# The four h transposes of an expert tile, one by one between the down products of the tile in front

## The chip, the cores and the metric

The kernel runs on one core of one Trainium2 chip. The metric is the device time of one execution in microseconds. A core has a tensor engine (TensorE, PE in the rows; its weight loads are PEld), a vector engine (VectorE, DVE), a scalar engine (ScalarE, ACT), GpSimd (POOL) and SyncE (SP), each with its own row of instructions; they meet by semaphores only.

## The reference

8,192 tokens of 256 numbers pass two layers, each on the normed input and added to it. The first layer is a gated product, the second a mixture of 8 experts of which each token takes two:

```python
x = x + _L0_attn_ref(_layernorm(x), W1, b1, W2, b2, W3, b3, A)
#   delta = softplus(xn @ W1.T + b1);  Bm = xn @ W2.T + b2;  Cm = xn @ W3.T + b3
#   y[b,l,d] = xn * delta * sum_n(Bm[n] * Cm[n])
x = x + _L0_ffn_ref(_layernorm(x), router, gating, up, down)
#   probs = softmax(xn @ router); weights, indices = top_k(probs, 2); weights = softmax(weights)
#   out = sum over the two experts e: weight_e * (silu(xn @ gating_e) * (xn @ up_e)) @ down_e
```
An expert's middle width is F = 512.

## The kernel before

The tokens are cut into 32 pairs of 128-token columns. A first stage computes layer one, routes each token and scatters its normed row to `sorted_rows` in memory, sorted by expert. The second stage takes the sorted rows in 135 tiles of 128 rows, each of one expert. A float32 product is made of three faster ones: each operand is split into a high and a low part (high x high, high x low, low x high), so every tile has a high and a low copy of its operands.

The first six pairs are handled in front of the tile loop. From then on one loop runs on each engine over the tiles, and the work of the remaining pairs is strewn into it: four tiles (`TURNS`) to a slot, and one part of a pair's work in each of the four. Iteration t of TensorE's loop (lines 1367 to 1390) holds, in this order:

- `transpose_h(t - 1)`: four 128x128 transposes of h into the PSUM bank `hbank`, line 1320,
- `down(t - 2)`: four products of the high h with the low down weights (line 1330), then four pairs of high x high (line 1334) and low x high (line 1335), all 256 columns wide, into `ybank`,
- if t mod 4 = 0, `products` of a pair (lines 1237 and 1241),
- `transpose_x(t + 2)`: two transposes, line 1296,
- if t mod 4 = 1 `ranking`, if 2 `second_transposes`, if 3 `logit` and `first_transposes`,
- `gate_up(t + 1)`: six products of 512 columns into the bank `gate`, six into `up` (lines 1311 to 1313).

I call an iteration's kind its t mod 4 as long as the pairs' work stands in it, and plain where none does (t = 104, 108, 110 to 112, 114 to 133).

ScalarE's loop has for each t, in this order: high h of t-1 (line 712, from `hbank`), the scaling of y of t-2 (line 727), high x of t+2 (line 702), the pair's work of that kind with its table loads (lines 796 and 811), and SiLU of t+1 (line 707, from `gate` into `h`). VectorE has fuse of t (line 1054, h times `up`), then low h of t-1 (line 1058), then low x of t+2 (line 1047), with the pair's work between them. GpSimd adds each scaled tile to the output in memory (line 532).

There is one `h`, one `hbank`, one `gate`, one `up`, one `ht` and one `ybank`. The order is written out by hand, and these semaphores hold it together: SiLU waits for the gate products of its tile and for `th_done` of the tile before it; fuse for SiLU and the up products; the h transposes for fuse (`h_done`) and for the low h of the tile before (`hl_done`); high h for the transposes (`th_done`) and for the down of the tile before (`down_done`); down for low h (`hl_done`), for y to be read (`y_ready`) and for its weights (`dhi_in`); the gate products for SiLU of the tile before (`act_done`) and low x of their own (`xl_done`).

Of the kernel before, what the change touches and what calls it, by code (L numbers as in the profile page):

```python
# [4 lines left out]
P = 128  # L5
# [10 lines left out]
FC = F // P  # L16
# [9 lines left out]
TILES = TOP_K * TOKENS // P + E - 1  # L26
# [15 lines left out]
def moe_program(nc, x_in, wz_in, bz_in, router_in, gate_up_in, down_in, out):  # L42
# [13 lines left out]
    def place(name, shape, dt):  # L56
        size = 1
        for s in shape[1:]:
            size *= s
        size *= 2 if dt == bf16 else 4  # L60
        t = nc.alloc_sbuf_tensor_at(name, shape, dt, offset=at[0])
        at[0] += -(-size // 32) * 32
        return t

    ident = place("ident", [P, P], f32)
# [24 lines left out]
    h = place("h", [P, F], f32)  # L90
# [77 lines left out]
    with ctx:  # L168
        def sem(name):
            return ctx.enter_context(nc.semaphore(name))  # L170
# [6 lines left out]
        hbank, xbank, ybank = hx[:, 0], hx[:, 1, 0:D], ybank2[:, 0:D]  # L177
# [115 lines left out]
        h_done = sem("h_done")  # L293
        th_done = sem("th_done")
        hh_done = sem("hh_done")
        hl_done = sem("hl_done")
# [18 lines left out]
        def need(eng, semaphore, value):  # L315
            if value > 0:
                eng.wait_ge(semaphore, value)
# [23 lines left out]
        def stages(s):  # L341

            return s + 2 in ALL_PAIRS, s + 1 in ALL_PAIRS, s in ALL_PAIRS, s - 1 in ALL_PAIRS, s - 2 in ALL_PAIRS
# [13 lines left out]
        with nc.Block() as block:  # L357
# [868 lines left out]
            def _(eng):  # L1226
                T = nc.tensor
# [4 lines left out]
                def products(s):  # L1232

                    eng.wait_ge(xt1_done, s + 1)
                    need(eng, z_free, s - 1 if s < FROM else s)
                    for c in range(G):
                        T.matmul(z_of(s)[:, c, 0:NZ], ones_row[:], bz[:], start=True, stop=False,
                                 skip_group_check=True)
                    for c in range(G):
                        for k in range(DC):  # L1240
                            last = T.matmul(z_of(s)[:, c, 0:NZ], xt_of(s)[:, c, k], wz[:, k], start=False,  # L1241
                                            stop=k == DC - 1, skip_group_check=True)
                    last.then_inc(z_done, 1)

                def ranking(s):
                    eng.wait_ge(chose, s - 1)
                    need(eng, counted, s - 2)
                    T.matmul(rank, upper[:], chosen[:], start=True, stop=False, skip_group_check=True)
                    T.matmul(rank[:, 1], ones[:], chosen[:, 0], start=False, stop=True, skip_group_check=True)
                    for c in range(G):  # L1250
                        last = T.matmul(total, ones[:], chosen[:, c], start=c == 0, stop=c == G - 1,
                                        skip_group_check=True)
                    last.then_inc(ranks, 1)

                def second_transposes(s):
                    eng.wait_ge(xn2, G * s)
                    if s < FROM:
                        need(eng, xt2_done, s - 1)
                    else:
                        eng.wait_ge(z_free, min(s + 1, PAIRS))  # L1260
                    p = s - 1
                    for c in range(G):
                        for k in range(DC):
                            last = T.transpose(x2_bank(s)[:, c, k], rows_of(p)[:, c, k * P:(k + 1) * P], ident[:])
                    last.then_inc(t2_done, 1)

                def logit(s):
                    eng.wait_ge(xt2_done, s)
                    need(eng, counted, s - 1)
                    for c in range(G):  # L1270
                        for k in range(DC):
                            last = T.matmul(lg[:, c], xt2_of(s)[:, c, k], router[:, k], start=k == 0, stop=k == DC - 1,  # L1272
                                            skip_group_check=True)
                    last.then_inc(logits, 1)

                def first_transposes(s):
                    eng.wait_ge(xn1, G * (s + 2))
                    if s < FROM:
                        need(eng, xt1_done, s + 1)
                    else:  # L1280
                        eng.wait_ge(xt2_done, s)
                    for c in range(G):
                        for k in range(DC):
                            last = T.transpose(x1_bank(s)[:, c, k], xn_of(s + 1)[:, c, k * P:(k + 1) * P], ident[:])  # L1284
                    last.then_inc(t1_done, 1)
# [6 lines left out]
                def transpose_x(k):  # L1292
                    eng.wait_ge(*loaded(k))
                    need(eng, xl_done, k)
                    for c in range(DC):
                        last = T.transpose(xbank[:, c * P:(c + 1) * P], xg[:, k % 2, c * P:(c + 1) * P], ident[:])  # L1296
                    last.then_inc(tx_done, 1)

                def expert_of(k):
                    if k % TURNS == 0:  # L1300
                        eng.wait_ge(tabled, table_slot(k))
                    return eng.value_load(table[0:1, 0, k:k + 1], min_val=0, max_val=E - 1)
# [10 lines left out]
                            last = T.matmul(bank, xg_t[:, k % 2, 1, c], hi[:, w], start=False, stop=c == DC - 1)  # L1313
                        last.then_inc(done, 1)

                def transpose_h(k):
                    need(eng, hl_done, k)
                    eng.wait_ge(h_done, k + 1)
                    for c in range(FC):
                        last = T.transpose(hbank[:, c * P:(c + 1) * P], h[:, c * P:(c + 1) * P], ident[:])  # L1320
                    last.then_inc(th_done, 1)

                def down(k, e):
                    lo = down_lo[:, bass.ds(e, 1), :].rearrange("p a n -> p (a n)")
                    hi = dhi[:, k % 2]
                    eng.wait_ge(hl_done, k + 1)
                    need(eng, y_ready, k)
                    for c in range(FC):
                        w = slice(c * D, (c + 1) * D)
                        T.matmul(ybank, ht[:, 0, c], lo[:, w], start=c == 0, stop=False, skip_group_check=True)  # L1330
                    eng.wait_ge(dhi_in[k % 2], 16 * (k // 2 + 1))
                    for c in range(FC):
                        w = slice(c * D, (c + 1) * D)
                        T.matmul(ybank, ht[:, 0, c], hi[:, w], start=False, stop=False, skip_group_check=True)  # L1334
                        last = T.matmul(ybank, ht[:, 1, c], hi[:, w], start=False, stop=c == FC - 1,  # L1335
                                        skip_group_check=True)
                    last.then_inc(down_done, 1)
# [29 lines left out]
                for t in range(TILES + 2):  # L1367
                    s, i = FROM + t // TURNS, t % TURNS
                    measures, enters, first, second, third = stages(s)
                    if t + 1 < TILES:  # L1370
                        experts[t + 1] = expert_of(t + 1)
                    if 1 <= t <= TILES:
                        transpose_h(t - 1)
                    if t >= 2:
                        down(t - 2, experts[t - 2])
                    if i == 0 and first:
                        products(s)
                    if t + 2 < TILES:
                        transpose_x(t + 2)
                    if i == 1 and third:  # L1380
                        ranking(s)
                    if i == 2 and second:
                        second_transposes(s)
                    if i == 3:
                        if second:
                            logit(s)
                        if enters:
                            first_transposes(s)
                    if t + 1 < TILES:
                        gate_up(t + 1, experts[t + 1])  # L1390
# [32 lines left out]
```

## Time and profile before

| | us |
|---|---|
| median of 3 runs | 887.34 (886.3 to 889.62) |
| the profiled execution | 886.0 |
| its span, first to last instruction | 884.2 |
| TensorE busy | 822.8 (93%) |
| VectorE busy | 535.7 (61%) |
| ScalarE busy | 521.2 (59%) |
| GpSimd busy | 416.7 (47%) |
| mean granted TensorE clock | 0.967 |

A row of a timeline gives the start, the time from it to the end, the engine, the line, and in brackets the idle time before it with what ended that. The ends of matmuls are modelled and overlap the start of the next one, so the pace of TensorE is read from start to start. The first product of a run whose weights are picked by a register (line 1330, line 1311) is recorded a little before it can really run. In a group's row "x540" is its count.

### The profile page before, as it was taken

The numbers are of one execution on the slowest core, as the hardware profiler recorded it, in microseconds if no ns is written. First come the engines' busy times: TensorE is split into PE (matmuls) and PEld (weight loads), VectorE is DVE, ScalarE is ACT, GpSimd is POOL, SyncE is SP. The second block draws the span as 40 slices with busy tenths as digits, with TensorE's granted clock in tenths as the row PEclk, the third lists the DMA queues.
The fourth block names the chain that finished last, engine by engine and source line by source line (L and its number), as shares of the span: only waits on it lengthen the run. The fifth ranks groups of instructions, "written<-read, shape, count | busy, mean of one in ns | idle before, by whom it ended". The sixth has DMA issues, their size and how long they took to land.

```text
span 884.2 us, 20628 instructions
## 1 busy us (share of the span) xinstructions
PE 822.8 (93%) x5122; PEld 725.0 (82%) x5122; DVE 535.7 (61%) x2115; ACT 521.2 (59%) x1078; POOL 416.7 (47%) x497
## 2 busy tenths in 40 slices
PE   6384799999999999999999999999999999899993
PEld 5374588888888888888888888888888888788882
DVE  4899766666666666666666666666665655443330
ACT  6585566666666666666666666666666654333331
POOL 3668245444544454445544544454444455433332
PEclk9767899999999999999999999999999999999997
DMA  8853467676666777677676777767676677776763
GB/s 324 338 208 128 139 158 190 182 179 183 177 172 176 183 187 185 181 171 184 186 187 175 188 186 176 185 162 187 178 182 175 168 182 175 210 168 161 179 149 68
DMA packets 78082, 160.71 MB, mean 182 GB/s; under 512 B 10259, under 2 KB 45077, under 8 KB 76821
## 3 DMA queue, kind: packets, MB, share of 16 engines
q1 hardware_dynamic: 52388, 124.33, 45.5%
q0 software_dynamic: 25584, 35.08, 22.3%
q8 instruction: 50, 0.82, 0.4%
q14 instruction: 60, 0.48, 0.2%
HBM read 111.46 MB, written 49.00 MB: 181 GB/s over the span
## 4 chain that ended last, share of the span: by engine, by line
PE 80%; DVE 7%; DMA 5%; ACT 3%; issue 2%; POOL 1%; SPq 1%; ACTq 0%; POOLq 0%; DVEq 0%
PE gate L1311 7%; PE ybank L1335 7%; PE ybank L1334 7%; PE ybank L1330 7%; PE gate L1313 6%; PE gate L1312 6%; PE up L1313 6%; PE up L1311 6%; PE up L1312 6%; PE hx L1320 6%; PE z L1241 6%; DMA out<-yt,idw 4%; PE hx L1296 3%; PE routing L1272 2%; PE z L1284 1%
## 5 line engine op out<-in xcount | busy, mean ns | idle before, releaser
L532 POOL DMA_INDIRECT out<-yt,idw x135 | 213.1, 1578 | 382.8 <-ACT yt L727 226.0
L1054 DVE TENSOR_TENSOR h<-h,up 128x512 f32<-128x512 f32 x135 | 92.8, 688 | 214.0 <-ACT h L707 212.2
L707 ACT ACTIVATE h<-gate 128x512 f32<-128x512 f32 x135 | 80.8, 599 | 205.0 <-PE hx L1320 202.5
L547 POOL DMA_INDIRECT sorted_rows<-rows,pos x120 | 118.3, 986 | 41.2 <-issue 41.2
L1335 PE MATMUL ybank<-dhi,ht 128*128 128x256 f32 x540 | 134.5, 282 | 0.0
L1334 PE MATMUL ybank<-dhi,ht 128*128 128x256 f32 x540 | 134.2, 281 | 0.0
L1058 DVE TENSOR_TENSOR ht<-hx,ht 128x512 fp32r<-128x512 f32 x135 | 92.9, 688 | 57.4 <-ACT ht L712 55.6
L712 ACT ACTIVATE ht<-hx 128x512 fp32r<-128x512 f32 x135 | 80.7, 598 | 70.0 <-PE ybank L1335 67.8
L1311 PE MATMUL gate<-gate_up_hi,xg_t 128*128 x270 | 118.2, 438 | 2.8 <-ACT h L707 1.8
L1313 PE MATMUL gate<-gate_up_hi,xg_t 128*128 x270 | 106.6, 395 | 0.0
L1312 PE MATMUL gate<-gate_up_lo,xg_t 128*128 x270 | 106.3, 394 | 0.0
L1313 PE MATMUL up<-gate_up_hi,xg_t 128*128 x270 | 106.0, 393 | 0.0
L1311 PE MATMUL up<-gate_up_hi,xg_t 128*128 x270 | 106.0, 392 | 0.0
L1312 PE MATMUL up<-gate_up_lo,xg_t 128*128 x270 | 105.1, 389 | 0.0
L1334 PEld LDWEIGHTS ybank<-dhi,ht 128*128 128x128 f32 x540 | 101.9, 189 | 0.0
L1335 PEld LDWEIGHTS ybank<-dhi,ht 128*128 128x128 f32 x540 | 101.9, 189 | 0.0
L1330 PE MATMUL ybank<-down_lo,ht 128*128 x540 | 97.1, 301 | 1.6 <-DVE ht L1058 1.6
L1320 PEld LDWEIGHTS hx<-ident,h 128*128 128x128 f32 x540 | 66.8, 140 | 19.3 <-DVE ht L1058 1.7
L1320 PE MATMUL hx<-ident,h 128*128 128x128 f32 x540 | 80.8, 272 | 1.5 <-DVE ht L1058 1.5
L524 POOL COPY idw<-xg 128x9 int32<-128x9 int32 x135 | 70.4, 522 | 10.0 <-DMA xg<-sorted_rows 8.1
L1330 PEld LDWEIGHTS ybank<-down_lo,ht 128*128 128x128 f32 x540 | 72.8, 190 | 1.8 <-issue 1.8
L702 ACT ACTIVATE xg_t<-hx 128x256 fp32r<-128x256 f32 x135 | 52.1, 386 | 25.6 <-PE hx L1296 24.7
(185 smaller groups left out, 1620.5 us busy)
## 6 DMA issues: line engine op xcount, KB each, us to landing
dhi<-down_high SPq DMA_DIRECT2D x135, 512.0 KB, 4.0
xg<-sorted_rows SPq DMA_DIRECT2D x135, 132.5 KB
gate_up_raw<-gate_up_in SPq DMA_DIRECT2D x8, 1024.0 KB, 9.8
x<-x_in SPq DMA_DIRECT2D x27, 256.0 KB, 3.9
out<-x SPq DMA_DIRECT2D x27, 256.0 KB, 4.7
down_raw<-down_in SPq DMA_DIRECT2D x8, 512.0 KB, 9.5
down_high<-dhi SPq DMA_DIRECT2D x8, 512.0 KB, 3.4
out<-yt,idw POOLq DMA_INDIRECT x135, 4.0
```

Source lines behind the costliest of these rows:

```text
L532: eng.indirect_dma_start(out, bass.IndirectOffsetOnAxis(idw[:, k % 8, 0:1].bitcast(u32), 0), yt[:, k % 2], None, compute_op=ALU.add).then_ ...
L547: eng.indirect_dma_start(sorted_rows, bass.IndirectOffsetOnAxis(pos[:, p % 2, k, c:c + 1], 0), rows_of(p)[:, c, :], None).then_inc(scatter ...
L707: A.activation(h[:], gate, ACT.Silu).then_inc(act_done, 1)
L1054: V.tensor_tensor(h[:], h[:], up, ALU.mult).then_inc(h_done, 1)
L1058: V.tensor_tensor(ht[:, 1].rearrange("p c n -> p (c n)"), hbank, ht[:, 0].rearrange("p c n -> p (c n)").bitcast(f32), ALU.subtract).then_i ...
L1311: T.matmul(bank, xg_t[:, k % 2, 0, c], hi[:, w], start=c == 0, stop=False)
L1312: T.matmul(bank, xg_t[:, k % 2, 0, c], lo[:, w], start=False, stop=False)
L1313: last = T.matmul(bank, xg_t[:, k % 2, 1, c], hi[:, w], start=False, stop=c == DC - 1)
L1320: last = T.transpose(hbank[:, c * P:(c + 1) * P], h[:, c * P:(c + 1) * P], ident[:])
L1330: T.matmul(ybank, ht[:, 0, c], lo[:, w], start=c == 0, stop=False, skip_group_check=True)
L1334: T.matmul(ybank, ht[:, 0, c], hi[:, w], start=False, stop=False, skip_group_check=True)
L1335: last = T.matmul(ybank, ht[:, 1, c], hi[:, w], start=False, stop=c == FC - 1, skip_group_check=True)
```

## The change

`transpose_h` no longer issues the four transposes of a tile together. It issues one, the c-th, and is called from `down`, between the c-th high x high and low x high products of the tile in front. Its waits stand before the first of the four and its signal `th_done` on the last, as before. Tile 0, in front of which there is no down, keeps its four together. No instruction is added or removed on any engine.

```diff
--- before.py
+++ after.py
@@ -1313,12 +1313,13 @@
                             last = T.matmul(bank, xg_t[:, k % 2, 1, c], hi[:, w], start=False, stop=c == DC - 1)
                         last.then_inc(done, 1)
 
-                def transpose_h(k):
-                    need(eng, hl_done, k)
-                    eng.wait_ge(h_done, k + 1)
-                    for c in range(FC):
-                        last = T.transpose(hbank[:, c * P:(c + 1) * P], h[:, c * P:(c + 1) * P], ident[:])
-                    last.then_inc(th_done, 1)
+                def transpose_h(k, c):
+                    if c == 0:
+                        need(eng, hl_done, k)
+                        eng.wait_ge(h_done, k + 1)
+                    last = T.transpose(hbank[:, c * P:(c + 1) * P], h[:, c * P:(c + 1) * P], ident[:])
+                    if c == FC - 1:
+                        last.then_inc(th_done, 1)
 
                 def down(k, e):
                     lo = down_lo[:, bass.ds(e, 1), :].rearrange("p a n -> p (a n)")
@@ -1332,6 +1333,8 @@
                     for c in range(FC):
                         w = slice(c * D, (c + 1) * D)
                         T.matmul(ybank, ht[:, 0, c], hi[:, w], start=False, stop=False, skip_group_check=True)
+                        if k + 1 < TILES:
+                            transpose_h(k + 1, c)
                         last = T.matmul(ybank, ht[:, 1, c], hi[:, w], start=False, stop=c == FC - 1,
                                         skip_group_check=True)
                     last.then_inc(down_done, 1)
@@ -1369,8 +1372,9 @@
                     measures, enters, first, second, third = stages(s)
                     if t + 1 < TILES:
                         experts[t + 1] = expert_of(t + 1)
-                    if 1 <= t <= TILES:
-                        transpose_h(t - 1)
+                    if t == 1:
+                        for c in range(FC):
+                            transpose_h(0, c)
                     if t >= 2:
                         down(t - 2, experts[t - 2])
                     if i == 0 and first:
```

On TensorE, in an iteration in which no pair's work stands, the start of the iteration before the change (hx is the tensor of which `hbank` is a half; ISA rows are register work of the sequencer):

```order
L1320 MATMUL hx<-ident,h 128x128 [waits h_done,hl_done]
L1320 MATMUL hx<-ident,h 128x128 x3
L1330 ISA [waits y_ready,hl_done]
L1330 MATMUL ybank<-down_lo,ht 128x256
L1330 ISA
L1330 MATMUL ybank<-down_lo,ht 128x256
L1330 ISA
L1330 MATMUL ybank<-down_lo,ht 128x256
L1330 ISA
L1330 MATMUL ybank<-down_lo,ht 128x256
L1334 MATMUL ybank<-dhi,ht 128x256 [waits dhi_in1]
L1335 MATMUL ybank<-dhi,ht 128x256
```

and the same place after it:

```order
L1331 ISA [waits y_ready,hl_done]
L1331 MATMUL ybank<-down_lo,ht 128x256
L1331 ISA
L1331 MATMUL ybank<-down_lo,ht 128x256
L1331 ISA
L1331 MATMUL ybank<-down_lo,ht 128x256
L1331 ISA
L1331 MATMUL ybank<-down_lo,ht 128x256
L1335 MATMUL ybank<-dhi,ht 128x256 [waits dhi_in1]
L1320 MATMUL hx<-ident,h 128x128 [waits h_done,hl_done]
L1338 MATMUL ybank<-dhi,ht 128x256
```

The four transposes have left the head of the iteration, and the first of them stands behind four low products and one high one; its wait for fuse went with it.

On TensorE, the passage from the down products to the gate products of such an iteration, before:

```order
L1335 MATMUL ybank<-dhi,ht 128x256
L1296 MATMUL hx<-ident,xg 128x128 [waits xl_done,tile_loaded1]
L1296 MATMUL hx<-ident,xg 128x128
L1311 ISA [waits act_done,xl_done]
L1311 MATMUL gate<-gate_up_hi,xg_t 128x512
L1312 REGISTER_ALU
L1312 MATMUL gate<-gate_up_lo,xg_t 128x512
```

and after:

```order
L1335 MATMUL ybank<-dhi,ht 128x256
L1320 MATMUL hx<-ident,h 128x128
L1338 MATMUL ybank<-dhi,ht 128x256
L1296 MATMUL hx<-ident,xg 128x128 [waits xl_done,tile_loaded0]
L1296 MATMUL hx<-ident,xg 128x128
L1311 ISA [waits act_done,xl_done]
L1311 MATMUL gate<-gate_up_hi,xg_t 128x512
L1312 REGISTER_ALU
L1312 MATMUL gate<-gate_up_lo,xg_t 128x512
```

The last transpose, which signals `th_done`, now stands one product before the end of down; the gate block and its wait for `act_done` are where they were. The rows of ScalarE, VectorE, GpSimd and SyncE are the same before and after.

## Rows read from the trace of the kernel before

**Rows 1.** The page's first part: busy us, share of the span, instructions
```profile
PE 822.8 (93%) x5122; PEld 725.0 (82%) x5122; DVE 535.7 (61%) x2115; ACT 521.2 (59%) x1078; POOL 416.7 (47%) x497
```

**Rows 2.** Waits, whole run: us in total, times, longest
```profile
ACT h L707 <- PE hx L1320: 202.5, 106, 3.1
...
PE gate L1311 <- ACT h L707: 1.8, 2, 0.9
```

**Rows 3.** Timeline, TensorE, iteration 129: start us, us, line, operation
```profile
839.18 0.60 PE L1320 MATMUL hx<-ident,h 128*128 128x128 f32 x4
839.53 0.71 PE L1330 MATMUL ybank<-down_lo,ht 128*128 x4
840.09 0.28 PE L1334 MATMUL ybank<-dhi,ht 128*128 128x256 f32 x1
...
840.92 0.28 PE L1335 MATMUL ybank<-dhi,ht 128*128 128x256 f32 x1
...
841.18 0.48 PE L1311 MATMUL gate<-gate_up_hi,xg_t 128*128 x1
```

**Rows 4.** Timeline, TensorE, 839.70: the last of the four transposes
```profile
839.50 0.27 PE L1320 MATMUL hx<-ident,h 128*128 128x128 f32 x1
```

**Rows 5.** Timeline, TensorE, iteration 71 (kind 3)
```profile
517.23 0.60 PE L1320 MATMUL hx<-ident,h 128*128 128x128 f32 x4
...
519.31 0.96 PE L1272 MATMUL routing<-router,xt 128*128 128x8 f32 x8
520.12 0.63 PE L1284 MATMUL z<-ident,xn 128*128 128x128 f32 x4
520.51 0.48 PE L1311 MATMUL gate<-gate_up_hi,xg_t 128*128 x1
```

**Rows 6.** Timeline, ScalarE, iteration 129
```profile
839.87 0.60 ACT L707 ACTIVATE h<-gate 128x512 f32<-128x512 f32 x1 [2.19 <-PE hx L1320]
```

**Rows 7.** Timeline, all engines, iteration 69 (kind 1)
```profile
506.84 0.60 PE L1320 MATMUL hx<-ident,h 128*128 128x128 f32 x4
...
508.30 0.60 ACT L707 ACTIVATE h<-gate 128x512 f32<-128x512 f32 x1
...
509.15 0.49 PE L1311 MATMUL gate<-gate_up_hi,xg_t 128*128 x1
```

**Rows 8.** Timeline, TensorE, iteration 70 (kind 2)
```profile
511.97 0.60 PE L1320 MATMUL hx<-ident,h 128*128 128x128 f32 x4
...
514.41 0.48 PE L1311 MATMUL gate<-gate_up_hi,xg_t 128*128 x1
```

**Rows 9.** Timeline, all engines, iteration 68 (kind 0)
```profile
499.78 0.60 PE L1320 MATMUL hx<-ident,h 128*128 128x128 f32 x4
...
502.47 0.60 ACT L712 ACTIVATE ht<-hx 128x512 fp32r<-128x512 f32 x1
...
503.98 0.48 PE L1311 MATMUL gate<-gate_up_hi,xg_t 128*128 x1
...
504.26 0.38 ACT L702 ACTIVATE xg_t<-hx 128x256 fp32r<-128x256 f32 x1 [0.83 <-PE hx L1296]
```

**Rows 10.** The page's costliest groups: low h, count, busy us, mean ns
```profile
L1058 DVE TENSOR_TENSOR ht<-hx,ht 128x512 fp32r<-128x512 f32 x135 | 92.9, 688 | 57.4 <-ACT ht L712 55.6
```

**Rows 11.** Timelines, TensorE and ScalarE, iteration 96 (late table load)
```profile
664.89 0.60 PE L1320 MATMUL hx<-ident,h 128*128 128x128 f32 x4
...
668.23 0.60 ACT L712 ACTIVATE ht<-hx 128x512 fp32r<-128x512 f32 x1
```

**Rows 12.** Waits from 711 to 768 us
```profile
PE hx L1296 <- DMA xg<-sorted_rows: 3.1, 2, 2.3
```

**Rows 13.** Two stretches: us, busy us by engine, granted clock, DMA
```profile
80.00:100.00 20.00, 10.55 (x47) 8.76 (x48) 16.85 (x57) 10.12 (x21) 12.26 (x16) 0.60 0.45 158
...
710.00:760.00 50.00, 48.28 (x307) 42.59 (x306) 25.45 (x114) 24.20 (x50) 26.63 (x31) 1.00 0.74 185
```

## The prediction

> **What bounds the kernel now.** I read the page's busy shares first, then the waits, then the timeline of one iteration of TensorE's tile loop of each kind. TensorE is busy 93% of the span, ScalarE 59% and VectorE 61% [rows 1], so a microsecond added on TensorE's own row of work is a microsecond of the span. The waits show the other side: ScalarE stood idle 202.5 us in total in front of SiLU (line 707) until the h transposes (line 1320) had ended, while TensorE waited for SiLU only 1.8 us in all [rows 2]. So SiLU starts when the last h transpose releases it, and today that is early enough to cost TensorE almost nothing. The question is how much of that lead the change spends.
>
> The chain is this. SiLU of tile t reads the one PSUM bank `gate` and writes the one buffer `h`. It may write h only when the transposes of tile t-1 have read it (`th_done`), and TensorE may fill `gate` for tile t+1 only when SiLU of tile t has read it (`act_done`). All three stand in one iteration t of TensorE's loop: transposes of t-1, down of t-2, gate of t+1. I count times from the start of an iteration's first instruction.
>
> **Where the last transpose stands, before and after.** In iteration 129 the four transposes start at 839.18 [rows 3] and the last at 839.50 [rows 4], so one takes (839.50 - 839.18) / 3 = 0.108 us and all four 0.43. The first high product starts at 840.09, so the four low products take 840.09 - 839.18 - 0.43 = 0.48. Eight high products: the last starts 0.83 after the first, 0.119 each [rows 3]. Afterwards the last transpose has in front of it four low products (0.48), seven high ones (0.83) and three transposes (0.32): it starts at 1.63 instead of 0.32, 1.31 later. Down still ends at the same place.
>
> **TensorE's own work.** No instruction comes or goes. A transpose streams 128 columns and takes 0.108 in a run; products that stream 8 columns over loaded 128x128 weights still take (520.12 - 519.31) / 8 = 0.10 each [rows 5]. I read both as the time of a weight load, which no place in the order removes, and take 0 for the moved work. Bounds: a switch between transpose and product happens 8 times instead of twice a tile; the last high product of iteration 129 to the gate block, over two transposes, shows nothing beyond their own 0.108, and I allow 0.006 a switch, 6 x 0.006 x 133 = +5 us (an estimate). Below, a transpose could fall to half the period of a 256-column product, 0.06: 4 x 0.05 x 133 = -27 us (rival 2).
>
> The Trainium skill (TensorE: Matmul & The Clock Gate, "LDWEIGHTS") gives a weight load of 128 columns as 128 / 1.2 = 107 ns, which the 0.108 above matches. The same page ("Back-to-back issue gap") puts a 128-column product with its load, in a stream where loads are pulled ahead, at about 81 ns. By the second figure the moved transposes would gain 4 x 0.027 x 133 = 14 us, an estimate that speaks against no change on TensorE.
>
> **The release behind it.** Last transpose to SiLU: 839.50 to 839.87 [rows 4, 6], 0.37. SiLU to the gate block, where the block is waiting for it: in iteration 69 SiLU starts at 508.30 and the gate block at 509.15, 0.85 [rows 7]. So after the change SiLU starts at 1.63 + 0.37 = 2.00 at the earliest, and the gate block at 2.00 + 0.85 = 2.85, say 2.84 with the unrounded starts. What is queued behind the waiting gate block is all of TensorE's rest of the iteration. Against 2.84 stands where the block starts today:
>
> - plain iterations, in which nothing stands between down and gate but the x transposes: 841.18 - 839.18 = 2.00 [rows 3]. Wait 0.84.
> - kind 1 (t mod 4 = 1; the ranking stands between): 509.15 - 506.84 = 2.31 [rows 7]. Wait 0.54.
> - kind 2 (second transposes): 514.41 - 511.97 = 2.44 [rows 8]. Wait 0.40.
> - kind 3 (logits and first transposes): 520.51 - 517.23 = 3.28 [rows 5]. Wait 0.
> - kind 0 (products of the first layer): 503.98 - 499.78 = 4.20 [rows 9]. Wait 0.
>
> Iterations of one kind repeat these spacings to 0.02 us through the run, but for the load of ScalarE's tables below.
>
> **What else the later release moves.** High h (line 712) follows SiLU on ScalarE, half a microsecond later than now (SiLU is 0.60 long, [rows 6]); fuse and low h on VectorE take 0.69 each [rows 10]. Low h ends by about 2.00 + 0.60 + 0.60 + 0.69 = 3.9, with the work between them by 4.9 in kind 2, and TensorE wants it at the next down, at 5.1 or later: hidden. In kind 0 a table load stands behind SiLU. High h moves from 502.47 by 1.31, and high x (line 702), which today waited idle for 0.83 [rows 9], then starts (502.47 + 1.31) + 0.9 = 504.7 instead of 504.26, about 0.45 late. So the softplus chain behind it reaches SiLU of kind 1 at 1.46 + 0.45 = 1.91, just inside the 2.00 of the transposes. Where the table load came late (high h at 668.23 - 664.89 = 3.34 [rows 11] instead of 2.69), it passes 2.00: eight of the 25 groups have high h past 2.86, and what they pass it by adds up to 2.3 us.
>
> **The sum.** Kind 1, t = 5 to 101, 25 times 0.54: 13.5. Kind 2, t = 2 to 106, 27 times 0.40: 10.8. Plain, t = 104, 108, 110 to 112 and 114 to 133, 25 times 0.84: 21.0. Iterations 105 and 109, where SiLU is already late today [rows 2]: 0.8 together, an estimate of half a plain wait each. Late table loads 2.3. Iteration 113 today waits 2.3 us for the rows of its tile [rows 12], and that load is issued before the iteration, so the wait in front of it is absorbed: -0.8. The end, where the last scaled tiles leave half a microsecond later: 0.5. Together 48.1. The profiled execution took 886.0, which gives 934.1; it lies 1.3 under the median of the runs, 887.34, and with that the time is **935 us**.
>
> **Rivals.**
> 1. *The forecast*: the gate bank waits for a later SiLU. 935 us, own range 926 to 945. Chance 0.70.
> 2. *Weight loads hide behind the 256-column products*, so that a moved transpose costs 0.06 instead of 0.108. For it: in a run each transpose is no longer than a load. Against it: a product of 256 columns takes 0.119, hardly longer than the load of its own successor, so it has no room for a second load. Iterations that don't wait gain 0.20 each (54: -11); in those that wait the last transpose moves up by three transposes' gain, 0.15 (79: -12). 48 - 23 = 25: 911 us. Chance 0.11.
> 3. *The same hiding, and the release is covered after all* (the other side): transposes at 0.06, with the gate block free because the 0.85 after SiLU is mostly TensorE's own ranking work of that iteration and not the release. 887 - 27 = 860 us. It decides once the gain per iteration exceeds the wait, 48 / 133 = 0.36 us on average, where hiding alone gives 0.20. Against it is that SiLU takes 0.60 and can't release the bank earlier than that. Chance 0.05.
> 4. *No change*: the wait is shorter than I think and the last 0.84 of slack holds it. It needs the gate block to start by 2.00, when SiLU starts at 2.00 itself; only if transposes complete out of the queue's order. 887 us. Chance 0.03.
> 5. *ScalarE's chain in kind 0 shifts by the whole 1.31*: then SiLU of kind 1 starts at 1.46 + 1.31 = 2.77, 0.77 more for 25 iterations, +19: 954 us. Against it is the 0.83 of idle time. Chance 0.08.
> 6. *The clock falls*. From 80 to 100 us TensorE was busy 10.55 of 20 us and the granted clock was 0.60; from 710 to 760 it was busy 48.28 of 50, short waits among it, and the clock was 1.00 [rows 13]. A wait of 0.84 in 5.70 lies near the second. If the last 20 plain iterations ran at the lower level (1.2 instead of 2.4 GHz), 4.86 x 20 = +97: 1,032 us. Chance 0.03.
>
> **The range.** 908 to 952 takes in the forecast, rival 2, the +5 of the switches and most of rival 5, and leaves out about 0.15. Within 0.5% (4.4 us) counts as the same, about what a measurement of this kernel can tell. Faster is rival 3, 0.05; same is rival 4, 0.03; slower the rest, 0.92.
>
> **What the changed kernel's profile would show.** Right: waits of the gate block (line 1311) for SiLU of some 40 us over about 75 iterations, in place of 1.8; the last h transpose 1.63 after an iteration's first low product and SiLU 0.37 behind it; plain iterations 5.70 long instead of 4.86, kind 1 some 5.67 instead of 5.13, kinds 0 and 3 as they were; transposes and products with the periods of today. Wrong: kinds 0 and 3 shorter (rival 2), kind 1 longer by over a microsecond (rival 5), granted clock under 1.00 between 100 and 870 us (rival 6), or gate blocks that start less than 0.6 after SiLU.

## The result and the profile after

The changed kernel takes 932.4 us (median of 4 runs, 931.6 to 933.9) against 887.5 of the kernel before: 1.0506 times as long, 95% interval 1.0481 to 1.0531. The forecast was 935. The profiled execution took 931.76 us with a span of 930.0, 45.8 longer than before.

The page's first part, which answers to [rows 1], and the line of its group for line 1311's products into `gate` (two of a block's six, the first of them the one that waits):

```profile
PE 836.2 (90%) x5122; PEld 732.9 (79%) x5122; DVE 534.6 (57%) x2115; ACT 515.4 (55%) x1078; POOL 416.4 (45%) x497
...
L1311 PE MATMUL gate<-gate_up_hi,xg_t 128*128 x270 | 119.4, 442 | 37.4 <-ACT h L707 32.1
```

The counts are the same and TensorE's busy share fell from 93% to 90%. The recorded idle time in front of the gate block went to 37.4 us. The waits of the whole run (us in total, times, longest), which answer to [rows 2]:

```profile
ACT h L707 <- PE hx L1320: 339.2, 124, 4.1
...
PE gate L1311 <- ACT h L707: 32.1, 54, 1.2
...
PE gate L1311 <- issue: 5.3, 28, 0.9
```

ScalarE's idle time in front of SiLU rose from 202.5 to 339.2 us, and behind SiLU TensorE now waits: 1.8 us in 2 places became 32.1 in 54, with 28 more that are put down to "issue", 82 in all. The idle time shown is too small, by about 0.25 us in plain iterations and kind 2 and 0.15 in kind 1, since the modelled end of the matmul in front reaches into it; start to start is the measure.

One plain iteration, 129, on TensorE (timeline, start us, us), to be laid beside [rows 3]:

```profile
879.98 0.64 PE L1331 MATMUL ybank<-down_lo,ht 128*128 x4
880.45 0.28 PE L1335 MATMUL ybank<-dhi,ht 128*128 128x256 f32 x1
880.57 0.27 PE L1320 MATMUL hx<-ident,h 128*128 128x128 f32 x1
...
880.80 0.28 PE L1335 MATMUL ybank<-dhi,ht 128*128 128x256 f32 x1
...
881.61 0.27 PE L1320 MATMUL hx<-ident,h 128*128 128x128 f32 x1
...
881.84 0.38 PE L1296 MATMUL hx<-ident,xg 128*128 128x128 f32 x2
882.82 0.49 PE L1311 MATMUL gate<-gate_up_hi,xg_t 128*128 x1 [0.60 <-ACT h L707]
```

The four low products take 0.47 us, a high product 0.12, and the last transpose starts 881.61 - 879.98 = 1.63 into the iteration. The x transposes are where they were (1.86). The gate block starts at 2.84, where it started at 2.00. The chain of waits over the same place (start us, us, what) says in four rows why:

```profile
881.77 0.12 PE hx L1320
881.98 0.61 ACT h L707
882.59 0.24 issue
882.82 0.49 PE gate L1311
```

Transpose, SiLU, release, gate block: 881.61 to 881.98 is 0.37, and 881.98 to 882.82 is 0.84.

Iteration 69, of kind 1, from the timeline of all engines, beside [rows 7]:

```profile
522.21 0.64 PE L1331 MATMUL ybank<-down_lo,ht 128*128 x4
...
524.21 0.60 ACT L707 ACTIVATE h<-gate 128x512 f32<-128x512 f32 x1
...
524.35 0.19 PE L1251 MATMUL routing<-chosen,ones 128*128 128x8 bf16 x2
...
525.06 0.49 PE L1311 MATMUL gate<-gate_up_hi,xg_t 128*128 x1 [0.52 <-ACT h L707]
```

SiLU at 2.00, gate block at 2.85 instead of 2.31; the ranking products are done half a microsecond before it.

**Where the 45.8 us are.** The length of every iteration, start to start, summed over the iterations of a kind and compared between the two profiled executions:

| iterations | count | mean before | mean after | sum of differences | forecast |
|---|---|---|---|---|---|
| kind 1 | 25 | 5.14 | 5.70 | +14.0 | +13.5 and late loads 2.3 |
| kind 2 | 27 | 5.26 | 5.70 | +12.0 | +10.8 |
| plain | 25 | 4.84 | 5.72 | +21.9 | +21.0 |
| kind 3 | 25 | 6.13 | 6.13 | +0.1 | 0 |
| kind 0 | 25 | 7.06 | 7.02 | -1.1 | 0 |
| 105, 109 | 2 | 6.07 | 6.31 | +0.5 | +0.8 |
| 113 | 1 | 7.38 | 5.71 | -1.7 | -0.8 |
| 134, and behind it | | | | +0.5 | +0.5 |
| in front of iteration 1 | | | | -0.5 | |

### The profile page after: what moved, and what is told of

It reads as the page before. It is cut to its first block, busy times and chain, and to the rows that moved or that the text cites. A ratio compares the mean times of both kernels' runs of the same rounds, so it can differ in the third digit from the quotient of the medians.

```text
span 930.0 us, 20628 instructions
## 1 busy us (share of the span) xinstructions
PE 836.2 (90%) x5122; PEld 732.9 (79%) x5122; DVE 534.6 (57%) x2115; ACT 515.4 (55%) x1078; POOL 416.4 (45%) x497
## 4 chain that ended last, share of the span: by engine, by line
PE 79%; DVE 7%; ACT 7%; issue 4%; DMA 2%; POOL 0%; ACTq 0%; SPq 0%; POOLq 0%; DVEq 0%
PE gate L1311 9%; PE ybank L1335 7%; PE ybank L1331 7%; PE gate L1313 6%; PE gate L1312 6%; PE up L1311 6%; PE up L1313 6%; PE up L1312 6%; PE hx L1320 6%; PE ybank L1338 6%; PE z L1241 5%; ACT h L707 4%; PE routing L1272 2%; PE hx L1296 2%; DMA out<-yt,idw 2%
## 5 line engine op out<-in xcount | busy, mean ns | idle before, releaser
L707 ACT ACTIVATE h<-gate 128x512 f32<-128x512 f32 x135 | 80.6, 597 | 341.9 <-PE hx L1320 339.2
L1338 PE MATMUL ybank<-dhi,ht 128*128 128x256 f32 x540 | 189.9, 363 | 0.0
L1311 PE MATMUL gate<-gate_up_hi,xg_t 128*128 x270 | 119.4, 442 | 37.4 <-ACT h L707 32.1
L1335 PE MATMUL ybank<-dhi,ht 128*128 128x256 f32 x540 | 152.1, 282 | 0.0
L1320 PE MATMUL hx<-ident,h 128*128 128x128 f32 x540 | 146.4, 272 | 0.0
L1335 PEld LDWEIGHTS ybank<-dhi,ht 128*128 128x128 f32 x540 | 103.6, 192 | 0.0
L1338 PEld LDWEIGHTS ybank<-dhi,ht 128*128 128x128 f32 x540 | 102.3, 189 | 0.0
L1311 PEld LDWEIGHTS gate<-gate_up_hi,xg_t 128*128 128x128 f32 x270 | 50.9, 189 | 58.6 <-issue 52.6
L1331 PEld LDWEIGHTS ybank<-down_lo,ht 128*128 128x128 f32 x540 | 82.5, 189 | 14.4 <-issue 4.0
L1331 PE MATMUL ybank<-down_lo,ht 128*128 x540 | 86.1, 282 | 3.6 <-DVE ht L1058 3.6
L1320 PEld LDWEIGHTS hx<-ident,h 128*128 128x128 f32 x540 | 75.3, 140 | 0.1
```

Source lines behind the costliest of these rows:

```text
L707: A.activation(h[:], gate, ACT.Silu).then_inc(act_done, 1)
L1311: T.matmul(bank, xg_t[:, k % 2, 0, c], hi[:, w], start=c == 0, stop=False)
```

## The experiments

All times are medians; a ratio is to runs of the kernel before on the same chip, in the same rounds. The medians of the kernel before in these groups were 886.5, 887.1 and 886.9. Two theories stand against each other throughout. The release theory: only the place of the last h transpose counts, through SiLU and the gate bank. The rival: transposes that stand between accumulating products cost TensorE time themselves. I write "last transpose at x" for its start in the iteration.

### The same strewing, in front

```diff
                     for c in range(FC):
                         w = slice(c * D, (c + 1) * D)
+                        if k + 1 < TILES:
+                            transpose_h(k + 1, c)
                         T.matmul(ybank, ht[:, 0, c], lo[:, w], start=c == 0, stop=False, skip_group_check=True)
```
(the call between the high products goes; in front of a transpose stand the same waits as in the change)

> The four h transposes stand one by one between the four low down products, so that the last one starts 0.68 us into the iteration. Release theory (what costs is only how late the last transpose is): SiLU by 1.05, the gate block could start at 1.90, before the 2.00 of a plain iteration, so no wait anywhere: 887 us, as before. Rival (what costs is that transposes stand between products at all, 0.34 us a tile by the change's 45 us over 133 tiles): about 932 us. Rival (weight loads of the transposes hide behind 256-column products): 860 to 880 us.

Measured: 887.5 us, ratio 1.0014 (0.9999 to 1.0029). Iteration 129 in the timeline, the first and the last transpose, SiLU and the gate block:

```profile
841.06 0.27 PE L1320 MATMUL hx<-ident,h 128*128 128x128 f32 x1
...
841.75 0.27 PE L1320 MATMUL hx<-ident,h 128*128 128x128 f32 x1
...
842.12 0.60 ACT L707 ACTIVATE h<-gate 128x512 f32<-128x512 f32 x1 [2.56 <-PE hx L1320]
...
843.07 0.48 PE L1311 MATMUL gate<-gate_up_hi,xg_t 128*128 x1
```

Four transposes stand singly between products, as in the change, and the gate block starts at 2.01 with no wait. Strewing is not what costs. The rest of the rival is small: iterations of kinds 0 to 3 are longer than before by 0.01 to 0.02 us each, 1.0 us together. Plain iterations are longer by 0.01 at the median; a few (104, 115, 116, 127) are longer by up to 1.7 us, while iteration 113 is 2.0 us shorter than before.

### One run, at three places

The diff is shortened to what the three kernels have in common:

```diff
+                    # behind the low products; or in front of high pair 2; or in front of the last product
+                    if k + 1 < TILES:
+                        for c in range(FC):
+                            transpose_h(k + 1, c)
```

> The four h transposes in one run behind the low down products: the last one starts at 0.48 + 0.32 = 0.80. Release theory: SiLU 1.17, gate block 2.02, 0.02 behind the 2.00 of a plain iteration and ahead of all other kinds: 887 to 889 us. If any lateness of the transposes cost in proportion (rival: 1.31 us late costs 45 us, so 0.48 late costs 17), 904 us.

> The four h transposes in one run behind the low products and two of the four pairs of high ones: the last starts at 0.48 + 4 x 0.119 + 0.32 = 1.28. Release theory: SiLU 1.65, gate block 2.50. Plain iterations wait 0.50 to 0.53, kind 1 0.19, kind 2 0.06, kinds 0 and 3 nothing: 25 x 0.52 + 25 x 0.19 + 27 x 0.07 - 1 = 19, so 906 us. In proportion to lateness (rival): 0.96 / 1.31 x 45 = 33, so 920 us. If it is the interleaving that costs: 887 us.

> The four h transposes in one run in front of the very last down product: the last one starts at 1.63, where the changed kernel has it, but they are not strewn. Release theory: the same as the changed kernel, 932 us within 1 us. If the strewing itself costs or gains something (6 more switches a tile between transposes and products), the difference to 932 shows it: 0.01 us a switch would be 8 us less here. If it is only the interleaving that costs: 887 us.

| | last transpose | SiLU | gate block, plain | us | ratio |
|---|---|---|---|---|---|
| before | 0.33 | 0.69 | 2.00 | 887 | |
| behind the low products | 0.80 | 1.17 | 2.01 | 885.8 | 0.9990 (0.9977 to 1.0003) |
| behind two high pairs | 1.28 | 1.65 | 2.49 | 904.8 | 1.0199 (1.0176 to 1.0223) |
| in front of the last product | 1.64 | 2.01 | 2.85 | 933.9 | 1.0532 (1.0507 to 1.0556) |
| the change (strewn) | 1.63 | 2.00 | 2.84 | 932.4 | 1.0506 (1.0481 to 1.0531) |

The middle one in the timeline, iteration 129:

```profile
855.40 0.64 PE L1331 MATMUL ybank<-down_lo,ht 128*128 x4
...
856.35 0.60 PE L1320 MATMUL hx<-ident,h 128*128 128x128 f32 x4
856.70 0.36 PE L1338 MATMUL ybank<-dhi,ht 128*128 128x256 f32 x1
...
857.05 0.60 ACT L707 ACTIVATE h<-gate 128x512 f32<-128x512 f32 x1 [3.48 <-PE hx L1320]
...
857.89 0.49 PE L1311 MATMUL gate<-gate_up_hi,xg_t 128*128 x1 [0.25 <-ACT h L707]
```

The gate block starts 1.21 us behind the start of the last transpose wherever it waits at all. A last transpose at up to about 0.8, 0.47 later than before, is free; then every further 0.1 us costs 0.1 us in each iteration whose gate block has used up its lead: between 1.28 and 1.63 that is three kinds of iterations, 77 x 0.35 = 27 us of the 28 that lie between 904.8 and 932.4. A cost in proportion to lateness is ruled out by the first row (904 expected, 885.8 measured). Strewn and in one run at the same place differ by 1.5 us, a little more than the 1 us I had allowed, with intervals that overlap; by kind of iteration the run is longer by 0.01 to 0.02 us each. So the six more switches of the strewn order cost nothing that shows.

### The wait taken away: a second h in the last tiles

```diff
+    h2 = xt[:].rearrange("p g c n -> p (g c n)")
+    def h_of(k):
+        return h2 if k > 112 and k % 2 else h[:]
...
-                    need(eng, th_done, k)
-                    A.activation(h[:], gate, ACT.Silu).then_inc(act_done, 1)
+                    need(eng, th_done, k - 1 if k > 112 else k)
+                    A.activation(h_of(k), gate, ACT.Silu).then_inc(act_done, 1)
```
(fuse and the h transposes use `h_of(k)` too)

> The changed kernel with a second h buffer for the odd tiles from 113 on (it lies in a buffer of the first layer that is free by then), so that SiLU there no longer waits for the transposes of the tile in front. Nothing else differs. Release theory: the gate block's wait goes in iterations 113 to 133, 21 x 0.86 = 18 us less than 932.4, so 914 us (up to 916 if iteration 113 waits for its tile's rows again as it did before the change); the other iterations keep their waits. Rival (strewn transposes cost TensorE time of themselves): 932 us.

> The kernel before with the same second h buffer from tile 113 on. Control: there is no wait of the gate block in the plain iterations, so both theories say no change, 887 us. If it gains as much as the changed kernel does (18 us), the second buffer helps by another way than the wait.

Measured: the changed kernel with it 914.9 us (1.0308, 1.0280 to 1.0336), 17.5 less than without; the kernel before with it 886.9 (0.9997, 0.9982 to 1.0013). Iteration 129 of the first, where line numbers are five higher than in the change (SiLU is line 712):

```profile
867.27 0.60 ACT L712 ACTIVATE xt<-gate 128x512 f32<-128x512 f32 x1 [0.31 <-PE gate L1318]
...
868.45 0.64 PE L1336 MATMUL ybank<-down_lo,ht 128*128 x4
...
870.08 0.27 PE L1325 MATMUL hx<-ident,h 128*128 128x128 f32 x1
...
870.45 0.47 PE L1316 MATMUL gate<-gate_up_hi,xg_t 128*128 x1
```

The last transpose is as late as in the change, 1.63. SiLU no longer waits for it and runs 1.18 us before the iteration begins, released by the gate products of its own tile, and the gate block starts at 2.00 again. This takes the wait away and leaves the strewn order, so it shows the cause directly, in the 21 iterations from 113 on. A second h for all tiles was not tried: the buffer borrowed here is free only once the first layer's work is done. Neither was a second gate bank; the kernel has all eight PSUM banks in use.

### Is kind 1 set by its own transposes or by ScalarE's chain?

Iteration 69 before had its gate block 0.85 behind SiLU, from which the forecast took the release time [rows 7]. That holds only if the block waited there. In kind 0 the x transposes were put in front of the first layer's products, so that ScalarE's chain to that SiLU starts earlier:

```diff
+                    if t + 2 < TILES:
+                        transpose_x(t + 2)
                     if i == 0 and first:
                         products(s)
-                    if t + 2 < TILES:
-                        transpose_x(t + 2)
```

> The kernel before with the two x transposes of a kind 0 iteration in front of the first layer's products instead of behind them. High x of that iteration then no longer holds ScalarE idle for 0.83 us, and SiLU of the next iteration (kind 1), which stands behind ScalarE's softplus chain, comes up to 0.8 us earlier. Theory: the gate block of kind 1 really waits for SiLU today, by about 0.11 us in 25 iterations, and that goes: 884.7 us, 2.8 less. Rival (the 0.85 from SiLU to the gate block in kind 1 is not a wait but TensorE's own work): no change, 887.4.

> The changed kernel with the x transposes in front of the first layer's products in kind 0. Release theory: in the changed kernel the wait of kind 1 is set by its own last h transpose at 1.63 (SiLU 2.00, gate block 2.85) and not by ScalarE's softplus chain, so that starting this chain 0.7 us earlier gives kind 1 nothing: 931 to 932.4 us (iteration 1, which has no down, may give 0.7). Rival (the softplus chain still sets SiLU in kind 1): as in the kernel before, 25 x 0.14 = 3.5 us and more go, 928 us or less.

> The kernel before with both moves that cost nothing by the release theory: x transposes in front of the products in kind 0, and the h transposes strewn between the low down products (last one at 0.69). Theory: the strewing neither costs nor gains, the x transposes give what they give alone: 881 to 883 us. Rival (strewing costs 0.005 us a switch, hidden in no wait): 4 us above the x-first kernel, 885 us.

On the kernel before: 881.3 us, ratio 0.9943 (0.9924 to 0.9961). The end of kind 0's chain in the timeline of ScalarE:

```profile
502.81 0.19 ACT L678 ACTIVATE small<-small 128x2 f32<-128x2 f32 x1
503.02 1.28 ACT L796 ACT_TABLE_LOAD   x1
504.31 0.60 ACT L707 ACTIVATE h<-gate 128x512 f32<-128x512 f32 x1
```

and iteration 69, of kind 1, in that of TensorE:

```profile
503.21 0.60 PE L1320 MATMUL hx<-ident,h 128*128 128x128 f32 x4
...
505.39 0.48 PE L1311 MATMUL gate<-gate_up_hi,xg_t 128*128 x1
```

Here SiLU moved from 1.46 to 1.10 (to 0.79 in 18 of the 25 iterations of kind 1) and the gate block from 2.31 to 2.18, where TensorE's own work ends: iterations of kind 1 went from 5.14 to 5.00 us. So the block did wait in the kernel before, by 0.14 us, a little more than the 0.11 I had expected. 25 x 0.14 is 3.6 us; kind 0 gave 0.9 and iteration 1, whose gate block went from 2.30 to 1.62, gave 0.7. That is the 5 us between the spans (884.2 and 879.2), where I had expected 2.8. The recorded waits had shown none of it, since 0.14 us lies under the modelled end of a matmul.

On the changed kernel: 933.3 us, 1.0519 (1.0494 to 1.0544), no gain, and 0.9 over the top of what I had expected. Its kind 1 stays at 5.69 us, with SiLU at 2.00. But this run doesn't decide between the two theories, for the edit did not start ScalarE's chain earlier here. High x of iteration 72 starts 4.76 us into it without the edit (544.49 - 539.73) and with it (545.06 - 540.30):

```profile
544.49 0.39 ACT L702 ACTIVATE xg_t<-hx 128x256 fp32r<-128x256 f32 x1
```

```profile
545.06 0.39 ACT L702 ACTIVATE xg_t<-hx 128x256 fp32r<-128x256 f32 x1
```

In the changed kernel high h is so late that the x transposes have ended before ScalarE comes to high x. What decides is the timeline of the changed kernel itself, at SiLU of iteration 73 (kind 1, from 546.75):

```profile
547.24 1.28 ACT L796 ACT_TABLE_LOAD   x1
548.75 0.60 ACT L707 ACTIVATE h<-gate 128x512 f32<-128x512 f32 x1 [0.23 <-PE hx L1320]
```

ScalarE's chain ended at 1.77 and SiLU stood idle until the transposes released it at 2.00. Over the 25 iterations the chain ends between 1.77 and 2.00, so the transposes set kind 1, in some of them by a hair.

With the h transposes strewn between the low products as well: 883.7 us, 0.9958 (0.9942 to 0.9975). That is nearer to the rival's 885 than to 881, but its interval overlaps that of the x-first kernel, so whether the strewing costs 2 us is not settled. In its profile kind 1 takes 5.05 instead of 5.00 us, kinds 0, 2 and 3 are 0.01 to 0.02 longer, 2.1 us together, and plain iterations take 4.93 instead of 4.90 (0.01 more at the median). Together with the 1.0 us of the first experiment this speaks for a small cost of strewing between the low products, 1 to 2 us.

The x-first order is the fastest kernel of this study, 0.6% under the kernel before.

## Why the prediction was right, and where it was not

- *The mechanism*: right. SiLU of tile t waits for the transposes of t-1 and holds the gate bank that TensorE needs next. Taking that wait away alone gave back 17.5 us of 18 expected, in the iterations where it was taken away.
- *The place of the last transpose*, 1.63: measured 1.63. *SiLU at 2.00*: 2.00. *Gate block at 2.84*: 2.84 in plain iterations, 2.85 in kinds 1 and 2.
- *Terms for kinds 1, 2 and plain*, 45.3 us: 47.9 measured, 0.02 to 0.04 us an iteration more than the terms. They were set from the gate block's start. In kind 2 the block moved by 0.41, and the twelve products behind its start took 2.86 us instead of 2.82. Of the 0.9 in plain iterations half lies in iteration 133, which has no x transposes and had its gate block at 1.86 before, and in 127, which now waits for its tile's rows.
- *Kind 1, SiLU at 2.00 and not at 2.77* (rival 5): right, but closer than the forecast made it look. High x came 0.28 us late in 14 of the 25 groups and up to 0.51, where 0.45 was forecast. The chain behind it reached SiLU at 1.77 to 2.00, where 1.91 was forecast.
- *TensorE's own work at 0*: right. A period of transpose, high product and high product in the strewn order is 880.80 - 880.45 = 0.35, the 0.108 + 2 x 0.119 of the forecast. No load is hidden (rival 2). The Trainium skill (TensorE: Matmul & The Clock Gate, "LDWEIGHTS (loading the stationary operand)") gives a weight load as its columns over 1.2, which makes 107 ns for 128 columns, an estimate; the measured period of 0.108 agrees. The 81 ns of its section "Back-to-back issue gap" differ from it, the measurement decides, and the 14 us of gain that they would have made did not come.
- *Late table loads*, 2.3 us: missed, 0 measured. The step took it that a load that came late before would come late again, 1.31 us further on. What had been late was not the table load but a register load in front of it (line 719, the expert number from `table`): up to 1.09 us long before, 0.57 at most after the change. In iterations 28, 52, 56, 72, 84, 88, 92 and 96, the eight late ones, it took 0.61 us or more. The two views of line 719 follow; duration is minimum, median, maximum in ns.

Before:

```profile
L719 ACTq TENSOR_LOAD <-table x135: 273/333/1085, 111.6 to 869.1; - x135
```

After:

```profile
L719 ACTq TENSOR_LOAD <-table x135: 271/283/573, 112.4 to 915.1; - x135
```

In iterations of kind 0 this load starts 0.71 into the iteration before, behind SiLU, and 2.02 after. In the three kernels in which it stands at 0.71 it is over 0.6 us in seven or eight of the 25 iterations, up to 1.13; in the four in which it stands at 2.02, in one at most, and 0.65 is the longest. In between it goes either way: at 1.08, up to 0.58 in the first experiment and up to 1.08 in the last. What stretches it is open. The step's arithmetic was sound: behind the longest of the changed kernel's loads in kind 0, 0.57 us in iteration 52, ScalarE's chain ended at 2.00, and behind one of 0.62 in the changed kernel with x first SiLU started at 2.03. The missing 2.3 us are luck of where the load came to stand.
- *Iteration 113*: absorbed 1.7 us, twice the 0.8 forecast. The wait for its tile's rows, 2.3 us [rows 12], was gone altogether. The runs fit with the load having got more time from the stalls in front of it: in the kernels whose plain iterations stall (the change, one run at 1.28 and at 1.63) there is no such wait in 113, and in those whose plain iterations don't, 113 and the few behind it still wait, together 2.4 us in the x-first kernel. I had counted only the stall of 113 itself.
- *Kind 0 at no change*: 0.04 us shorter each, 1.1 in all. The gate block starts at 4.20 as before; the twelve products of 512 columns from there on take 2.82 us instead of 2.86. Why their pace changes, here and in kind 2, is open.
- *The clock* (rival 6): no loss. The granted clock over the plain stretch of the changed kernel, busy us of TensorE in the second number:

```profile
764.00:880.00 116.00, 103.31 (x611) 88.38 (x610) 41.14 (x110) 38.75 (x85) 40.88 (x47) 1.00 0.63 157
```

Late loads (2.3), kind 0 (1.1), iteration 113 (0.9), the stages in front of the loop (0.5) and iterations 105 and 109 (0.3) made the forecast too high, the gate terms 2.6 too low. So the sum of 48.1 against 45.8 looks better than its small terms were.

## What to carry to other kernels

Before an instruction is moved later, look at what its semaphore releases, and follow that through to the next wait of the bound engine. Here the lead was 2.00 - (0.33 + 1.21) = 0.46 us in plain iterations, 0.9 in kind 2 and 1.7 in kind 3, and only lateness beyond it costs, microsecond for microsecond. A single buffer written by one engine and read by another (h), in front of a single bank (gate), makes such a lead short, and the trace shows it as idle time of the released engine, ended by the moved instruction, long before it shows as a wait. And a short wait in front of a matmul, here one of 0.14 us, doesn't appear in the list of waits at all: compare starts.

## What the runs showed of the hardware

A transpose of 128x128 float32 takes 0.108 us of TensorE's time in a run. Singly between 256-column products it takes the same: transpose and two products have a period of 0.35 us, against 0.108 + 2 x 0.119. (The product behind a single transpose is recorded only 0.03 us after it, so the period of the three is what can be read.) From the start of the last transpose to an activation that waits for it takes 0.37 us, and from the start of a 0.60 us activation to the matmul that waits for it 0.84 to 0.85. A product of the gate and up blocks, 512 columns, took 0.227 to 0.236 us from start to start (not counting the first of a block). A load of a register from SBUF on ScalarE's sequencer took 0.27 to 1.19 us over the kernels here, and a table load behind it exactly 1.283 us each of 27 times.
